# A graph and expert network: the sparse row made by a ScalarE mask and a GpSimd product, and the mixing stage written out in full

### What does this kernel compute?

```python
# end of layer 2
sel = jnp.take_along_axis(expert_out, topk_idx[:, :, :, None], axis=2)
y = x + jnp.sum(topk_w[..., None] * sel, axis=2)
y = (y - mean(y)) / jnp.sqrt(var(y) + EPS) * gamma + beta
# layer 3, feat = _layernorm(x)
h_self = feat @ W_self
h_neigh = feat @ W_neigh
h_sparse = _maxk(h_neigh, 32)          # the 32 largest of each row, else 0
summed = jax.ops.segment_sum(h_sparse[src], dst, num_segments=n)
return h_self + summed / jnp.maximum(deg, 1.0)[:, None]
```

### What does the change do?

The marker is -2^127 in place of the lowest finite number. ScalarE makes Relu(-2^-126 x - 1) of the struck row, which is 1 for the marker and 0 for the other values, and GpSimd multiplies this mask by the row. The VectorE pass that did both is gone. The product comes at lag 6 in place of 5, and the store of the row with it. ScalarE takes the second norm's deviation as the first thing in its step, ahead of the gather's indices and the scaling. The gather buffers are no longer cleared. All five rounds of steps are written out on every engine; no loop is left in the stage.

```diff
...
@@ class Mix
-            def clear(self, pool):
-                nc.gpsimd.memset(self.Y[:], 0.0).then_inc(self.cleared, 1)
-                pool.wait_ge(self.cleared, 1)
@@ sparse_products
-            STRUCK = -3.4028235e38
+            STRUCK = -2.0 ** 127
+                minus_one = sb("m0minus_one", [P, 1], F32, c)
@@ gpsimd
-                    mixer.clear(pool)
+                    nc.gpsimd.memset(minus_one[:], -1.0).then_inc(S["one_set"], 1)
...
                             mixer.add(pool, nc.gpsimd, t, s, r, H[:, s, :])
-
-                    tile_steps(pool, step, 1, peeled=2)
+                        if x := at(6):
+                            t, s = x
+                            wait_tile(pool, S["masked"], t)
+                            nc.gpsimd.tensor_tensor(WK[:, s, :], WK[:, s, :], HD[:, s, :], ALU.mult).then_inc(S["sparse"], 1)
+
+                    tile_steps(pool, step, 6, peeled=IT)
@@ sync
-                        if x := at(5):
+                        if x := at(6):
                             t, s = x
                             wait_tile(sp, S["sparse"], t)
                             hs_stores.store(sp, rows_of(hs_dram, t), WK[:, s, :], s)
...
-                    tile_steps(sp, step, 5, peeled=2)
+                    tile_steps(sp, step, 6, peeled=IT)
@@ scalar
+                        if x := at(3):
+                            x_norm.deviation(act, *x)
                         if x := at(0):
                             mixer.indices(act, *x)
                         if x := at(1, True):
                             mixer.scale(act, *x)
-                        if x := at(3):
-                            x_norm.deviation(act, *x)
+                        if x := at(6):
+                            t, s = x
+                            act.wait_ge(S["replaced"], t * 4 + 4)
+                            nc.scalar.activation(WK[:, s, :], WK[:, s, :], ACT.Relu, bias=minus_one[:], scale=-2.0 ** -126).then_inc(S["masked"], 1)
...
-                    tile_steps(act, step, 5, peeled=2)
+                    act.wait_ge(S["one_set"], 1)
+                    tile_steps(act, step, 6, peeled=IT)
@@ tensor
-                    tile_steps(pe, step, 6, peeled=2)
+                    tile_steps(pe, step, 6, peeled=IT)
@@ vector
                         strike(x5, 3)
-                        if x5:
-                            t5, s5, _ = x5
-                            dve.wait_ge(S["replaced"], t5 * 4 + 4)
-                            nc.vector.scalar_tensor_tensor(WK[:, s5, :], WK[:, s5, :], STRUCK, HD[:, s5, :],
-                                                           ALU.is_equal, ALU.mult).then_inc(S["sparse"], 1)
-                    tile_steps(dve, step, 5, peeled=2)
+                    tile_steps(dve, step, 5, peeled=IT)
```

More of the change, by code:

```diff
@@ L621, in tile_steps @@
                     turn(i, u)
-            with eng.Fori(peeled, IT) as i:
-                for u in range(TU):
-                    turn(i, u)
+            if peeled < IT:
+                with eng.Fori(peeled, IT) as i:
+                    for u in range(TU):
+                        turn(i, u)
             for u in range(most):
@@ L2057, in __init__ @@
                 self.w = sb(tag + "w", [P, TU, 2], F32, c)
-                self.cleared, self.idx_ready, self.w_ready, self.scaled, self.once, self.twice = (
-                    sem(tag + n) for n in ("cleared", "idx_ready", "w_ready", "scaled", "mixed_once", "mixed_twice"))
+                self.idx_ready, self.w_ready, self.scaled, self.once, self.twice = (
+                    sem(tag + n) for n in ("idx_ready", "w_ready", "scaled", "mixed_once", "mixed_twice"))
                 self.NB = NB
-            def clear(self, pool):
-                nc.gpsimd.memset(self.Y[:], 0.0).then_inc(self.cleared, 1)
-                pool.wait_ge(self.cleared, 1)
             def indices(self, act, t, s):
@@ L2116, in sparse_products @@
                 S = {n: sem("M0" + n) for n in ("centred", "x_ready", "mean_ready", "n_ready", "turned", "nT_ready", "dense",
-                                                "dense_in", "max8", "replaced", "sparse", "w_in", "summed")}
+                                                "dense_in", "max8", "replaced", "masked", "sparse", "w_in", "summed", "one_set")}
                 hs_stores = Stores("M0")
```

### Where does the old version spend its time?

How to read it: one execution, slowest core, us unless ns; L and a number is a source line. 1 busy time by engine, 2 the same in 40 slices (tenths; PEclk the granted TensorE clock), 3 DMA queues, 4 the chain that set the end, 5 groups by cost and what they waited for, 6 DMA issues and landing times. The chain is left out here.

```text
span 1461.7 us, 27478 instructions
## 1 busy us (share of the span) xinstructions
PE 1127.2 (77%) x7229; PEld 963.8 (66%) x7230; DVE 805.1 (55%) x2677; ACT 406.9 (28%) x1281; POOL 744.1 (51%) x819
## 2 busy tenths in 40 slices
PE   1479988998997469999993766748888897488880
PEld 0478888887886269999992333327767786477660
DVE  7476888888656621111114889837776334733335
ACT  3201212222223224444443444340000011344330
POOL 6677777777400042222225555347667772077770
PEclk9998999999998589999996899955589895689995
DMA  5655555555300069999992222143333342333337
GB/s 181 168 152 137 139 142 148 145 142 142 100 10 15 11 236 351 349 353 353 348 346 92 80 79 79 50 154 107 101 97 109 115 116 74 120 120 97 96 97 267
DMA packets 186763, 219.96 MB, mean 150 GB/s; under 512 B 69103, under 2 KB 148503, under 8 KB 186382
## 3 DMA queue, kind: packets, MB, share of 16 engines
q1 hardware_dynamic: 148240, 125.81, 26.8%
q0 software_dynamic: 32352, 87.30, 20.5%
q10 hardware_dynamic: 6046, 5.40, 1.2%
HBM read 187.33 MB, written 32.19 MB: 150 GB/s over the span
## 5 line engine op out<-in xcount | busy, mean ns | idle before, releaser
L773 POOL DMA_INDIRECT O0G<-n_rows,src_tab x260 | 266.8, 1026 | 90.0 <-issue 86.9
L773 POOL DMA_INDIRECT O1G<-sparse_rows,src_tab x188 | 180.4, 960 | 106.5 <-issue 89.8
L1890 POOL DMA_INDIRECT e0xs<-token_rows,e0idx x64 | 60.5, 945 | 194.5 <-ACT e0idx L1977 192.5
L792 PE MATMUL O0ps_sums<-O0OH,O0G 128*128 128x80 f32 x1040 | 138.9, 291 | 16.9 <-DMA O0G<-n_rows,src_tab 15.9
L2031 DVE TENSOR_TENSOR e0ys<-e0ps_y,NR 128x256 f32<-128x256 f32 x64 | 27.2, 425 | 221.1 <-PE e0ps_y L1949 221.1
L792 PEld LDWEIGHTS O0ps_sums<-O0OH,O0G 128*128 128x128 f32 x1040 | 131.5, 205 | 23.1 <-issue 19.4
L792 PEld LDWEIGHTS O1ps_sums<-O1OH,O1G 128*128 128x128 f32 x752 | 118.4, 244 | 19.6 <-issue 17.2
L792 PE MATMUL O1ps_sums<-O1OH,O1G 128*128 128x80 f32 x752 | 119.0, 328 | 15.3 <-DMA O1G<-sparse_rows,src_tab 8.8
L1935 PE MATMUL e0ps_h<-e0xT,e0W 128*128 128x128 f32 x1024 | 127.2, 279 | 1.8 <-DMA e0W<-in_L_ffn_w 1.8
L1935 PEld LDWEIGHTS e0ps_h<-e0xT,e0W 128*128 128x128 f32 x1024 | 121.8, 195 | 2.1 <-DMA e0W<-in_L_ffn_w 2.1
L1949 PE MATMUL e0ps_y<-e0W,e0hidT 128*128 128x256 f32 x512 | 121.4, 381 | 0.0
(11 more groups left out here) (371 smaller groups left out, 2396.9 us busy)
## 6 DMA issues: line engine op xcount, KB each, us to landing
e0W<-in_L_ffn_w SPq DMA_DIRECT2D x128, 512.0 KB, 5.9
O0EA<-in_edge_attr SPq DMA_DIRECT2D x97, 128.0 KB, 2.9
expert_out<-e0ys SPq DMA_DIRECT2D x64, 128.0 KB, 5.4
O0G<-n_rows,src_tab POOLq DMA_INDIRECT x260
e1W_all<-in_L_ffn_w SPq DMA_DIRECT2D x16, 256.0 KB, 5.6
n_rows<-NR SPq DMA_DIRECT2D x5, 640.0 KB
token_rows<-O0N SPq DMA_DIRECT2D x25, 128.0 KB, 2.5
m0own<-token_rows SPq DMA_DIRECT2D x25, 128.0 KB, 2.7
```

The lines of the kernel that those rows point to most:

```text
L773: pool.indirect_dma_start(out=self.G[:, s, k, :], out_offset=None, in_=self.rows_dram, in_offset=bass.IndirectOffsetOnAxis(ap=src_tab[:, g ...
L792: last = nc.tensor.matmul(self.ps[o % 2][0:rows.shape[1], half * P:half * P + WINDOW], rows, self.OH[:, h, k, 0:WINDOW], start=(k == 0), s ...
L1890: pool.indirect_dma_start(out=xs[:, s, :], out_offset=None, in_=token_dram, in_offset=bass.IndirectOffsetOnAxis(ap=idx[:, s:s + 1], axis=0 ...
```

### What were the times without the change?

| | before |
|---|---|
| time, median of 3 runs | 1465.14 us |
| span of the profiled execution | 1461.7 us |
| the profiled execution's own time | not given apart; the three runs are 1461.52 to 1465.9 us |
| mixing stage, first clearing to last sum of its products | 779 to about 962 us |
| VectorE busy, whole span | 805.1 us (55%) |
| GpSimd busy, whole span | 744.1 us (51%) |

### What was predicted before the run?

VectorE was taken to set the mixing stage's pace; the returned masking pass, less collisions and a longer end, plus clearing and loop overhead, summed to 11 to 13 us: 1465 becomes 1453 us, 8 times in 10 between 1446 and 1461.

### Did it help?

Run time went down by 0.63%.

The kernel takes 1453.54 us with the change (median of four runs, 1451.05 to 1457.6) against 1463.33 us before in the same comparison (1460.89 to 1465.9). The ratio is 0.9937, 95% interval 0.9912 to 0.9962. The profiled execution took 1457.6 us, the longest of the four; its span is 1455.9 us.

The account below looks back on a forecast made before the run.

Parts of the forecast that it names:

- The pass comes back nearly whole, 11 to 13 us, because VectorE hardly waits: Mixing stage, VectorE: removing the masking pass, 12.7 us in 25 calls, returns nearly all of it; VectorE waits only 11 to 13 us.
- The GpSimd product collides with VectorE's two-operand passes and costs 2 us: Mixing stage: more GpSimd work stretches VectorE's two-operand passes, 467 ns minimum and 986 ns maximum, giving 2 us back.
- The missing clearing gains 2 us at the start: Start of the mixing stage: the 2231 ns clearing before the first gather goes, 2 us gained.
- The end loses 1 us to the longer chain of mask and product: End of the mixing stage: mask and product after the last strike, about 1.1 us against 0.43 us, 1 us lost.
- The written-out steps gain 1 us: Mixing stage loops: loop overhead, by the idle time named "issue", is worth perhaps 1 us.
- The way to slower: ScalarE's longer queue and dense products at their slow time: Mixing stage: products at 1221 ns make ScalarE's loop about 7 us a tile, kernel near 1482 us; slower by over 0.3%: 0.08.

### Why was the prediction right, and what was mis-sized?

The main cause of the gain is that VectorE, the engine that sets the pace of the mixing stage, no longer runs the masking pass. With the ScalarE mask and the GpSimd product alone, on the kernel before, the stage took 175.7 us in place of 184.9; with the whole change it took 172.7 us, and with the pass put back on VectorE and all else kept 187.1 us, the kernel then 1465.65 us. TensorE's granted clock, which rose with the change from 0.94 to 1.00 between 845 and 905 us, is not the cause in the steps: from 806 to 946 us of the kernel before no wait of VectorE for the copy of the dense products is on record, so faster ones could not have helped it there.

The forecast was 1453 us, between 1446 and 1461; measured were 1453.54 us. The direction and the main cause were right; that the number is met so closely is luck. It was a gain of 12 us on 1465.14 us, while the gain measured was 9.8 us on 1463.33 us. By the traces of one execution each the start gave 0.4 us, the steps 9.6 us and the end 2.2 us, and the handover took 1.6 us back; three of the smaller terms were off by 1.6 us or more, and their errors cancelled. Point by point:

- *The pass comes back nearly whole, 11 to 13 us, because VectorE hardly waits.* Right in direction and as a gross figure. VectorE's undisturbed step, from one centring pass to the next, fell from 5.95 to 5.49 us, 0.46 us in each of 25 tiles, which would be 11.5 us in all. The measured steps between tiles 4 and 24 fell less, from 6.33 to 5.95 us on average, and the mask and product alone, with all their side effects, shortened the stage by 9.2 us and the kernel by 4.3 us (ratio 0.9947 to 0.9988).
- *The GpSimd product collides with VectorE's two-operand passes and costs 2 us.* The size was right by luck and the partner wrong for this kernel. The excess of these passes over their undisturbed time rose from 6.0 to 7.7 us. All 18 stretched passes overlap one of GpSimd's additions of the gathered rows, only one of them the product too, and with the product left out the excess was 8.3 us. With GpSimd's two additions of the gathered rows held until VectorE's second pass of the step was done, it vanished: the passes took 11.8 us each, 471 and 470 ns on average. The additions are as many as before; what differs is the phase in which VectorE's step meets them. With the change the second pass has a median of 935 ns against 468 before: it meets an addition in most steps, and the commonest step is 5.97 us. The collision that the forecast had in mind does exist: with only the old ScalarE order put back 16 of 34 stretched passes began during the product, at 0.56 to 0.57 us each, about 1.6 us by 16 times 0.1 us. How much excess there is depends on who meets whom; over the kernels of this study it lay between 0.2 and 12.2 us, with the same number of GpSimd additions in each.
- *The missing clearing gains 2 us at the start.* Mis-sized: the first centring pass started 10.51 us after the stage's first instruction, 10.95 before. The first gather went out 1.9 us sooner (1.24 us after that instruction, 3.16 before), but ScalarE still waited for the gathered rows, until 7.06 us against 7.50 before. The wait that ends last there is that for the rows, not the one for the clearing.
- *The end loses 1 us to the longer chain of mask and product.* Wrong in sign within the stage: from the last centring pass to the last copy of the sums it took 21.3 us against 23.6. The last tiles' passes are saved there too, and the last four sum products took 1.56 us at the full granted clock, where they had taken 2.92 us at about half of it. That clock is not the change's in every variant: with the product kept, but the additions held, the same four took 2.93 us. What the longer chain does cost stands behind the stage, and the forecast put it at nothing: the next stage waits for GpSimd's drain, its closing instruction, which ends 4.9 us after the start of its last operation. This operation now is the last product at 953.8 us, so the handover from the last copy to the next stage took 2.72 us against 1.10.
- *The written-out steps gain 1 us.* Right by its own sign, the idle time named "issue": with the loops put back it was 1.1 us more. The stage of that one execution took 3.7 us more; the rest were waits of VectorE for ScalarE's copy, at a lower TensorE clock from 815 to 845 us, and for its own reciprocal. Whether writing out saves more than the 1.1 us is not shown: the kernel's ratio, 0.9958 with loops (0.9930 to 0.9986) and 0.9937 without (0.9912 to 0.9962), does not tell.
- *The way to slower: ScalarE's longer queue and dense products at their slow time.* It did not come about in the middle, where the granted clock was 0.94 to 1.00 against 0.90 to 0.94 before. The mechanism is real, though. With the product left out the clock stayed at 0.89 to 0.94, four dense products took up to 3.68 us in place of 1.98, VectorE waited 4.7 us for their copy and the stage took 178.0 us, though the total, 1455.39 us, is not clear of the change's. And with GpSimd's additions held the queue behind them became the pace, at 6.39 us a step. That ScalarE now takes the deviation first made no difference: in the old order the stage took 172.6 us.

The terms do not add up over the parts. The change without its main part, that is the pass put back, was 2.2 us slower in the stage than the kernel before (ratio of the totals 1.0000 to 1.0055), and the passes' excess had doubled from 6.0 to 12.2 us, most of it (8.4 us) in passes that began during a gather with an addition right behind it: what the other parts give depends on the phase in which VectorE and GpSimd meet.

### What carries over to other kernels?

When one engine is busy for nine tenths of a stage, moving a pass from it to engines with room can pay most of its length, though the new way is longer; here the undisturbed step lost 0.46 us a tile for a mask and a product of 0.50 and 0.72 us elsewhere, and with this alone 9.2 us of the pass's 12.7 came back in the stage, 7.2 of them in the steps. Look then at what ends last: a GpSimd operation near the end of a stage put its drain of 4.9 us in the way of the next one. VectorE passes with two operands in on-chip memory and GpSimd operations that read it held each other up here, so look at their maximum and median beside their minimum, and at the phase in which they meet, before blaming the newest operation. A wait that takes a collision away must itself lie off every ring between the engines: holding the additions until VectorE's second pass cured the collisions completely and gave all of the gain back.

### What did the runs show of the hardware that was not expected?

- GpSimd's addition and VectorE's two-operand pass did not share: an addition that began 0.03 us after a pass took 1.02 us in place of 0.73, and a pass that began 0.09 us after an addition 0.94 us in place of 0.47. The Trainium skill, page "SBUF — State Buffer", section "SBUF: two separate sides", says that VectorE with two SBUF inputs and a GpSimd operation that reads SBUF contend for an exclusive lock, and the one that starts first holds it for its whole instruction. The trace agrees, by those two pairs, on which of the two is held up. The one behind is not held up as a whole, though: in the seven traces that have any, each pass that was stretched by a running addition or product ended 0.28 to 0.30 us after it, where a pass alone takes 0.47, and each GpSimd operation behind a pass ended 0.57 to 0.60 us after it, where alone it takes 0.72.
- A third case lengthens both. A pass that began while GpSimd was issuing a gather, with an addition right behind the gather, took up to 1.08 us, and that addition 0.90 to 0.95. It was half of the stretched passes with the masking pass put back on VectorE, 16 of 33 and 8.4 us. When it happens is a matter of nanoseconds: in that trace a pass that began 0.27 us after the gather's start took 0.47 us, one that began 0.28 us after it 1.08 us. Why was not tested.
- VectorE's passes with one input were not stretched: with the change 46 of the 200 maxima and replacements ran wholly inside a GpSimd addition or product, and all 200 took 0.40 to 0.43 us.
- GpSimd's drain at a step end ended 4.89 to 4.90 us after the start of its last operation in all eight traces, whether that was an addition or a product (0.72 to 0.73 us long), where ScalarE's was done 0.02 us after its last copy. With the last product at 953.8 us it ended 1.64 us after the last copy; without products near the end it was over before.
- TensorE's granted clock was higher with the extra GpSimd operation. From 845 to 905 us it was 1.00 in all five kernels with the product. Without it, it was 0.94 before the change, 0.94 and 0.89 with the product left out, and 1.00 and 0.89 in the two halves with the pass put back. With the change TensorE's sums wait for GpSimd, 27.6 us over the stage, beside 19.7 us for the transposed copy, so that its idle time comes in two waits a step; with the product left out TensorE waits 42.2 us for the transposed copy alone, in 25 waits, and some dense products after such a wait ran at half the clock (1204 ns at 877.5 us against a median of 593). The two mostly go together in these runs; that the one causes the other was not tested apart.
